# A fused attention and mixture-of-experts kernel: values products and router products stream 96 columns

### What is the reference?

```python
Q, K, V = heads(LN(x) @ Wq.T + bq), heads(ctx @ Wk.T + bk), heads(ctx @ Wv.T + bv)
A = softmax(where(mask, -inf, Q @ K.T / sqrt(32)))
x = x + merge_heads(A @ V) @ Wo.T + bo            # A @ V: 32 output columns a head
xf = LN(x)
logits = xf @ router_w + router_b                 # 8 output columns
gates = softmax(top 2 of logits, the others -inf)
x = x + sum_e gates_e * expert_e(xf) + shared_1(xf) + shared_2(xf)
```

### What was edited?

A values product takes the columns of its own head and of the two behind it (as far as there are any) and writes them to `o_ps`; the columns of the later heads are written again by these heads' own products, which begin with `start`. The router product takes the 8 columns of its chunk and the 88 behind them, and writes 96 columns of its PSUM bank, of which only the first 8 are read. The router's weights get 96 more columns, filled with 1.0 at the start, so that the last chunk has something to read.

```diff
+SPAN = 3 * DH
...
-        router_sb = sb("router_sb", [P, DC, E])
+        router_sb = sb("router_sb", [P, DC * E + SPAN])
...
-            sp.dma_start(router_sb[:], router_w.rearrange("(c p) e -> p c e", p=P)).then_inc(small_in, 16)
+            sp.dma_start(router_sb[:, 0:DC * E].rearrange("p (c e) -> p c e", c=DC), router_w.rearrange("(c p) e -> p c e", p=P)).then_inc(small_in, 16)
...
+            link(nc.gpsimd.memset(router_sb[:, DC * E:], 1.0))
...
-                            ins = nc.tensor.matmul(r_to[:, 0:E], h_t[:, c * P:(c + 1) * P], router_sb[:, c, :],
+                            ins = nc.tensor.matmul(r_to[:, 0:SPAN], h_t[:, c * P:(c + 1) * P], router_sb[:, c * E:c * E + SPAN],
                                                    start=c == 0, stop=c == DC - 1)
...
-                            ins = nc.tensor.matmul(o_ps[:, h * DH:(h + 1) * DH], p_sb[n % 2][:, k * P:(k + 1) * P],
-                                                   vals[width][:, tile_k * D + h * DH:tile_k * D + (h + 1) * DH],
+
+                            cols = min(SPAN, D - h * DH)
+                            ins = nc.tensor.matmul(o_ps[:, h * DH:h * DH + cols], p_sb[n % 2][:, k * P:(k + 1) * P],
+                                                   vals[width][:, tile_k * D + h * DH:tile_k * D + h * DH + cols],
                                                    start=tile_k == 0, stop=tile_k == width.ktiles - 1)
```

### What did one profiled run look like?

The page is one execution under the profiler, slowest core; times in us unless marked ns, Lnnn a source line. Parts: engine busy times, 40 slices in busy tenths (PEclk is TensorE's granted clock), DMA queues, the critical chain, the costliest instruction groups (busy, mean ns, idle before and its releaser), DMA issues.

```text
span 849.3 us, 15722 instructions
## 1 busy us (share of the span) xinstructions
PE 773.2 (91%) x4370; PEld 606.0 (71%) x4371; DVE 516.8 (61%) x1611; ACT 243.7 (29%) x758; POOL 275.4 (32%) x275
## 2 busy tenths in 40 slices
PE   0789999997899999999998889999999998999996
PEld 0558877774568888887874647777777776888885
DVE  6466677763466566676662684444444448677775
ACT  3034444442025434454341002222222231000000
POOL 5213333332312242233311591951800005232221
PEclk9898999998899999999999899999999999999999
DMA  9440111111050010103101613753423223223222
GB/s 331 141 163 27 39 38 38 63 39 53 7 176 27 15 37 26 39 14 105 57 25 57 243 44 100 253 173 107 164 99 99 99 74 87 74 87 98 74 86 86
DMA packets 39492, 75.74 MB, mean 89 GB/s; under 512 B 7632, under 2 KB 13776, under 8 KB 38928
## 3 DMA queue, kind: packets, MB, share of 16 engines
q1 hardware_dynamic: 26688, 40.27, 14.7%
q0 software_dynamic: 7568, 25.43, 9.1%
q10 hardware_dynamic: 5184, 9.44, 3.0%
HBM read 48.65 MB, written 26.48 MB: 88 GB/s over the span
## 4 chain that ended last, share of the span: by engine, by line
PE 75%; DVE 8%; ACT 6%; issue 6%; SPq 3%; DMA 2%; ACTq 0%; DVEq 0%; POOL 0%; POOLq 0%
PE s_ps L900 12%; PE s_ps L936 9%; PE m_ps L768 7%; PE o_ps L832 6%; PE s_ps L793 6%; PE p_ps L824 5%; PE o_ps L953 5%; ACT probs L1002 4%; PE m_ps L920 3%; PE s_ps L761 3%; PE p_ps L694 3%; PE m_ps L761 3%; PE o_ps L920 3%; PE m_ps L688 2%; PE p_ps L688 2%
## 5 line engine op out<-in xcount | busy, mean ns | idle before, releaser
L1002 ACT ACTIVATE probs<-probs,neg_max 128x128 f32<-128x128 f32 (+1 forms) x256 | 113.6, 447 | 62.5 <-DVE neg_max L1216 62.5
L900 PE MATMUL s_ps<-big_r,q_r 128*128 x432 | 103.2, 394 | 1.2 <-DVE q_r L1392 1.1
L832 PEld LDWEIGHTS o_ps<-bias_v,p_sb 128*128 128x128 f32 x768 | 94.8, 193 | 3.4 <-DVE o_h L1240 2.3
L1216 DVE CUSTOM_DVE_ANT_0 probs<-s_ps,bias_v 128x128 f32<-128x128 f32 (+1 forms) x256 | 78.0, 354 | 31.3 <-PE s_ps L793 22.1
L793 PE MATMUL s_ps<-big_r,q_r 128*128 128x512 f32 x288 | 95.4, 441 | 1.7 <-DVE bias_v L1171 1.1
L900 PEld LDWEIGHTS s_ps<-big_r,q_r 128*128 128x128 f32 x432 | 79.9, 188 | 23.2 <-issue 7.6
L832 PE MATMUL o_ps<-bias_v,p_sb 128*128 128x32 f32 x768 | 96.1, 269 | 0.0
L620 POOL DMA_INDIRECT expert_in<-h_sb,slot_u x32 | 32.9, 1028 | 178.9 <-DVE slot_u L1276 174.0
L936 PE MATMUL s_ps<-big_r,q_r 128*128 128x512 f32 x336 | 81.8, 400 | 2.6 <-DVE big_r L1321 1.9
L936 PEld LDWEIGHTS s_ps<-big_r,q_r 128*128 128x128 f32 x336 | 63.2, 191 | 16.6 <-DVE big_r L1321 2.7
L824 PE MATMUL p_ps<-ident,probs 128*128 128x128 f32 x384 | 61.5, 284 | 13.6 <-ACT probs L1002 11.9
(11 more groups left out here) (224 smaller groups left out, 1343.4 us busy)
## 6 DMA issues: line engine op xcount, KB each, us to landing
expert_out<-probs ACTq DMA_DIRECT2D x36, 256.0 KB, 2.0
big<-in_L_ffn_routed_w_dram SPq DMA_DIRECT2D x12, 512.0 KB, 7.5
big<-in_L_ffn_routed_w_dram POOLq DMA_DIRECT2D x12, 512.0 KB, 5.9
x_sb<-expert_in SPq DMA_DIRECT2D x19, 256.0 KB, 2.6
xn<-expert_in SPq DMA_DIRECT2D x19, 256.0 KB, 2.8
x_sb<-in_x_dram SPq DMA_DIRECT2D x17, 256.0 KB, 2.7
big<-in_mask_BxSxS_bk_dram SPq DMA_DIRECT2D x4, 1024.0 KB, 9.1
out_dram<-acc SPq DMA_DIRECT2D x16, 256.0 KB, 2.0
```

The source lines that it names most:

```text
L832: ins = nc.tensor.matmul(o_ps[:, h * DH:(h + 1) * DH], p_sb[n % 2][:, k * P:(k + 1) * P], vals[width][:, tile_k * D + h * DH:tile_k * D + ...
L900: ins = nc.tensor.matmul(bank[k], row_part[k][i][:, c * P:(c + 1) * P], big_r[:, ds(at[k] + (ring_at[j] + c * 2 * F), 2 * F)], start=c == ...
L1002: nc.scalar.activation(p, p, ACT.Exp, bias=neg_max[:, s:s + 1], scale=-1.0, accum_out=row_sum[:, s:s + 1]).then_inc(exp_ok, 1)
L1216: nc.vector.tensor_tensor_reduce(probs[:, width.at(h):width.at(h) + width.keys], src, bias, -SCALE, -2 * MASKED, ALU.add, ALU.min, neg_max ...
```

### How long did it take before?

| | before |
|---|---|
| time, median of 3 runs | 854.63 us (849.05 to 855.35) |
| the profiled execution: time, span | 851.08 us, 849.3 us |
| mean granted TensorE clock | 0.972 |
| TensorE busy, matmuls | 773.2 us, 91% |
| VectorE busy | 516.8 us, 61% |
| ScalarE busy | 243.7 us, 29% |
| GpSimd busy | 275.4 us, 32% |
| chain that ended last, share of TensorE | 75% |
| values product (L832), 768 records | 96.1 us, mean 269 ns |
| router product (L809), 72 and 56 records | 8.9 and 6.7 us |

### What did the forecast say?

TensorE was taken to bound the attention tiles, near 100% busy. Clock falls of about 5 us, with edges somewhat more, gave a gain of about 6 us: 854.6 - 6 = 848.6 us, range 842.0 to 856.0.

### Did it help?

The edit hardly moved the run time (-0.49%).

The changed kernel is faster by half a per cent: 848.43 us (median of 22 runs, 844.19 to 851.24) against 853.03 us (22 runs, 847.73 to 859.11), ratio 0.9951 with a 95% interval of 0.9934 to 0.9969. By the ratio that is 0.0049 x 853, about 4.2 us; the medians differ by 4.6 us.

The account below looks back on a forecast made before the run.

Parts of the forecast that it names:

- The extra columns are free: In the attention tiles, 96 columns fit in the shadow of weight loading: 0 to 1 us on all 768 records.
- Columns streamed in the values products hold the clock: In the attention tiles, streamed columns count as work for the clock gate; tripling them should prevent most falls.
- Three falls: Stretches 65 to 70, 90 to 95, 165 to 170: lowered clock on full TensorE loses about 5 us, edges somewhat more.
- the sum: Losses at three low-clock stretches in the attention tiles: 2.5 + 1.0 + 1.45, about 5 us.
- the forecast gain of 6 us: Whole kernel: about 6 us saved, from 854.6 to 848.6 us, by preventing most falls of the granted clock.
- The slow side: Values products: 768 records each move to 0.110 us, 768 x 0.009 = 7 us, clock falls as before; 861.5 us.

### Why was the prediction right, and where its steps were not?

The main cause of the gain is the granted clock in the attention tiles. In both traces of the kernel before it falls from 2.4 to 1.2 GHz four times between the first values product and the last output projection, at about 65, 90, 166 and 453 us, apart from the passage between the batches; in both traces of the changed kernel it does not fall there at all. In attention this makes 3.15 us (405.79 against 402.64 us). With the values products alone made wide, the kernel took 847.6 us, ratio 0.9943 (0.9916 to 0.9970), and the clock held in attention; with the router products alone, 852.2 us, ratio 0.9986 (0.9965 to 1.0007), and the clock still fell in a tile. The mean granted clock of the whole execution was 0.965 to 0.977 in 29 runs of the kernel before and 0.978 to 0.986 in 12 runs with only the values products wide. So the wide values products are enough for the gain.

Point by point:

- *The extra columns are free, because a narrow product is paced by loading its 128 weight columns.* The price was right. A tile with two key tiles takes 26.75 us before and after; one with one key tile takes 19.48 before, where the clock didn't fall, and 19.51 after. With 160 columns instead, these tiles took 27.30 and 19.93 us: what hides the columns has an end. That it is the weight load and not another least time per product was not separated: eight records of 160 columns took 0.98 us, 0.123 us each, which is more than the 0.101 of 32 columns and less than the 0.137 of a pace by columns alone (0.110 for 128 columns, times 160/128). The Trainium skill says in "TensorE: Matmul & The Clock Gate", section "What happens when you issue a matmul", that the next weights load while the present product runs; these tile times agree with such an overlap.
- *Columns streamed in the values products hold the clock; an assumption that no row showed.* Borne out for the kernel as a whole. With only the values products wide and the start as before, TensorE waited 1.66 us for ScalarE just where a wait of 1.37 us stood ahead of the first fall before, and no fall followed. The same page of the Trainium skill, section "The HAM clock gate", says that the clock follows how busy the array has been recently. The busy share in the profile doesn't show this: TensorE was 91% busy in both kernels, at a mean granted clock of 0.972 before and 0.983 after. That it is the number of columns, and not something else that a wider product brings, such as its further writes to PSUM, was not separated: 64 columns did as much as 96 (ratio 0.9950), and one kernel with 160 still fell, after a wait of 2.66 us. Nor are wide values products needed at each place: with only the router products wide the four falls of before were gone as well, but a new one in the seventh tile, with the slow passage behind it, took the time back.
- *Three falls cost 2.5 + 1.0 + 1.45, about 5 us.* This step failed: it is too large. With the edges counted in the same way (clocks of 0.97, 0.85, 0.86 and 0.95 in the stretches beside them), the sum would even be 6.8 us. In tile times they gave back 1.70 + 0.63 + 0.62 = 2.95 us, and the 1.70 is partly another, shorter wait in the first tile (with only the values products wide and the start as before, that tile took 18.53 us against 20.02, so about 1.5 us is the fall). I counted a stretch at a low clock as lost in full. But where the engine goes on to wait for another engine, part of the delay is taken out of that wait. In the first tile of before, the transposes behind the slow products start with no wait at all:

```profile
66.55 1.75 PE L832 MATMUL o_ps<-bias_v,p_sb 128*128 128x32 f32 x8
68.33 1.11 PE L824 MATMUL p_ps<-ident,probs 128*128 128x128 f32 x4
```

  With only the values products wide, the same transposes wait 1.35 us for ScalarE and start no earlier, at 68.40 us. The tile with the fall at 90 us and a tile without one show the same, both from the trace of before:

```profile
88.21 0.81 PE L824 MATMUL p_ps<-ident,probs 128*128 128x128 f32 x4 [0.47 <-ACT probs L1002]
...
91.19 0.99 PE L824 MATMUL p_ps<-ident,probs 128*128 128x128 f32 x4
...
108.35 0.66 PE L824 MATMUL p_ps<-ident,probs 128*128 128x128 f32 x4 [0.47 <-ACT probs L1002]
...
110.90 0.66 PE L824 MATMUL p_ps<-ident,probs 128*128 128x128 f32 x4 [0.60 <-ACT probs L1002]
```

  At full clock the second of these transposes waits 0.60 us for ScalarE; at the low clock it waits for nothing, so 0.60 us of the loss was free. From the first of these transposes to the second takes 2.98 us at the fall and 2.55 without one.
- *What the sum left out.* Three terms were not in it. The fall at the end of attention, visible before as a clock of 0.88 and 0.78 in 450 to 460 us, was worth 1.67 us; it lies in the 16 products that only keep the clock up, first before, then after:

```profile
453.27 5.30 PE L694 MATMUL p_ps<-ones 128*128 128x512 bf16 x16
```

```profile
450.64 3.61 PE L698 MATMUL p_ps<-ones 128*128 128x512 bf16 x16
```

  The start became 1.2 us shorter. The passage from the first batch to the second became 1.2 us longer (31.41 against 30.17 us between two output projections): TensorE stands idle there, 6.3 us before and 8.0 us after, the clock is low in both, and from the end of the idle time to the next output projection it takes 7.30 us before and 8.50 after. That passage took 29.86 us with only the values products wide, so its length is not a price of the wide columns. 2.95 + 1.67 - 1.24 - 0.2 (all the rest of attention) + 1.2 makes 4.4 us. The forecast time of 848.6 us met 848.4 by luck: the median of before had come down from 854.6 to 853.0 us with more runs, and against the forecast gain of 6 us the gain was 4.2 us by the ratio, a sum of terms that I had partly too large and partly not seen.
- *The slow side: columns not hidden, 861.5 us.* It did not come about; the tile times rule it out.

What stays open is the start. In the kernel of before (both traces) and with only the values products wide, the first values product came at 53.98 to 54.08 us; with the router's part in, at 52.50 to 52.81 us, but at 53.44 us in the kernel with 160 columns, which has that part too. TensorE's first transposes come 2.3 us sooner in the changed kernel (28.55 against 30.88 us), after a wait whose end the profile puts down to nothing ("issue"). So 1.2 of the 4.2 us are seen in the traces but not explained. With only the values products wide the gain came without it: from the first values product to the last output projection that kernel took 401.29 us, 4.5 us less than before.

### What carries over to other kernels?

Where narrow products on TensorE are not paced by their columns (here most likely by loading their weights), more columns cost next to nothing up to a point (96 beside 128 weight columns here), and streaming idle ones can keep the granted clock up across short waits; look for stretches of low clock on a busy TensorE before trying it. Price such a stretch by the length of the whole tile with and without it, not by the clock alone, since the waits that follow absorb a part (here about 0.6 us of tile time was left of each of two falls counted at 1.7 us with their edges). Take a second trace of the kernel before one explains differences of 1 to 2 us.

### What was not expected of the hardware?

- Falls of the clock repeat: the same kernel lost it in the same tiles in two executions (20.14 and 20.13 us, then 20.14 and 20.14). They can move: with only the router products wide, a start 1.2 us earlier and the same narrow values products, the first six tiles and the end of attention were clean and the seventh tile took 21.30 us. Whether the shift or the router products moved the fall was not separated.
- Twice the columns were enough: 64 columns gave a ratio of 0.9950 (0.9926 to 0.9973), like 96.
- A clock of 0.50 came on an engine that was 73% busy in the stretch before (3.63 of 5 us in 60 to 65 us of the kernel before, with no single wait over 1.4 us).
